# Fixed slot regions per expert, routing in rounds, and accumulating scatters in a mixture-of-experts kernel

**Profile.** The page is one execution under the profiler, slowest core; times in us unless marked ns, Lnnn a source line. Parts: engine busy times, 40 slices in busy tenths (PEclk is TensorE's granted clock), DMA queues, the critical chain, the costliest instruction groups (busy, mean ns, idle before and its releaser), DMA issues. The chain is left out here.

```text
span 1455.2 us, 29128 instructions
## 1 busy us (share of the span) xinstructions
PE 1269.1 (87%) x8576; PEld 1056.9 (73%) x8576; DVE 821.0 (56%) x2217; ACT 830.1 (57%) x2120; POOL 640.1 (44%) x645
## 2 busy tenths in 40 slices
PE   6967999999999999999999995208999999999930
PEld 3645777777777777777777765208999999999930
DVE  4772555555555545555555552307777777777737
ACT  4564766666666666666666653007666666666610
POOL 5626776766767676766777630250000000000034
PEclk9977999999999999999999996558999999999975
DMA  8003111011111111011111100236666666666314
GB/s 297 2 0 109 52 30 51 22 51 36 43 36 36 51 29 51 22 51 36 43 36 36 30 16 21 103 113 218 209 202 204 208 213 211 204 209 209 129 58 123
DMA packets 117091, 138.37 MB, mean 95 GB/s; under 512 B 7488, under 2 KB 102464, under 8 KB 117056
## 3 DMA queue, kind: packets, MB, share of 16 engines
q1 hardware_dynamic: 113984, 129.55, 27.8%
q0 software_dynamic: 3072, 8.39, 1.8%
HBM read 119.30 MB, written 18.61 MB: 95 GB/s over the span
## 5 line engine op out<-in xcount | busy, mean ns | idle before, releaser
L1118 DVE CUSTOM_DVE_ANT_0 ps<-ps,causal 128x256 f32<-128x256 f32 (+3 forms) x512 | 246.8, 510 | 216.8 <-PE ps L902 209.0
L989 ACT ACTIVATE probs<-ps,shift 128x256 f32<-128x256 f32 (+3 forms) x512 | 267.0, 529 | 133.1 <-DVE shift L1118 125.8
L1679 POOL DMA_INDIRECT y<-expert_rows,slots x32 | 31.5, 984 | 435.9 <-PEq L1649 426.4
L1516 PE MATMUL ps<-rowsT_high,w_high 128*128 128x256 f32 x736 | 211.3, 287 | 4.5 <-DVE w_low L1607 4.5
L1516 PE MATMUL ps<-rowsT_low,w_high 128*128 128x256 f32 x736 | 209.4, 285 | 0.0
L1516 PE MATMUL ps<-rowsT_high,w_low 128*128 128x256 f32 x736 | 209.3, 284 | 0.0
L901 PE MATMUL ps<-k_high,q_parts 128*128 128x256 f32 (+3 forms) x512 | 182.2, 369 | 2.4 <-POOL q_parts L1067 2.4
L924 PE MATMUL ps<-ident,probs 128*128 128x128 f32 x1280 | 181.7, 276 | 1.0 <-ACT probs L989 0.7
L1607 DVE TENSOR_TENSOR w_low<-w_raw,w_high 128x512 fp32r<-128x512 f32 x276 | 180.8, 685 | 0.0
L934 PE MATMUL ps<-probsT,v 128*64 128x256 f32 x1280 | 166.9, 389 | 0.9 <-DVE probsT L1135 0.5
L924 PEld LDWEIGHTS ps<-ident,probs 128*128 128x128 f32 x1280 | 144.3, 141 | 27.4 <-issue 18.8
(11 more groups left out here) (188 smaller groups left out, 2677.2 us busy)
## 6 DMA issues: line engine op xcount, KB each, us to landing
w_raw<-in_w SPq DMA_DIRECT2D x69, 1024.0 KB, 5.0
scales<-row_scales SPq DMA_DIRECT2D x128, 128.0 KB, 3.2
wq_raw<-in_wq SPq DMA_DIRECT2D x32, 256.0 KB, 2.7
rows<-slot_rows SPq DMA_DIRECT2D x23, 256.0 KB, 4.8
expert_rows<-result SPq DMA_DIRECT2D x23, 256.0 KB, 4.8
slot_rows<-zeros SPq DMA_DIRECT2D x5, 1024.0 KB, 10.5
wkv_raw<-in_wkv SPq DMA_DIRECT2D x16, 256.0 KB, 2.7
x<-in_x SPq DMA_DIRECT2D x4, 512.0 KB, 6.4
```

Source lines behind the costliest of these rows:

```text
L989: act.activation(probs[:, u % 2, h, 0:n], ps[:, SCORES + h, 0:n], ACT.Exp, bias=shift[:, u % 2, h:h + 1], scale=-1.0, accum_out=total[:, p ...
L1118: dve.tensor_tensor_reduce(bank, bank, causal[:, S - n:S], -float(HD) ** -0.5, -NEG, ALU.add, ALU.min, shift[:, u % 2, h:h + 1]).then_inc( ...
L1516: last = pe.matmul(ps[:, UP + m % 4, at:at + BLK], parts[x][a][:, par, c, m * P:(m + 1) * P], rowsT[b][:, par, c * BLK:(c + 1) * BLK], sta ...
```

**Starting point.**

| | before |
|---|---|
| time, median of 3 runs | 1458.06 us (1457.23 to 1459.01) |
| the profiled execution's own time | 1457.54 us |
| its span in the profile | 1455.2 us |
| TensorE busy | 1269.1 us (87%) |
| VectorE, ScalarE, GpSimd busy | 821.0, 830.1, 640.1 us |
| moved by DMA | 138.37 MB, mean 95 GB/s |
| indirect gathers of the combine stage | 32, mean 984 ns each, 0.30 us between two |

**Reference program.**

```python
def moe(h, gate_w, w1, w2, w3):          # E, F, TOPK = 8, 1024, 2;  T = 2048 tokens, width 256
    t = h.reshape(-1, hd)
    probs = softmax(t @ gate_w)
    topw, topi = top_k(probs, TOPK)
    topw = topw / sum(topw)
    combine = zeros((T, E)).at[arange(T)[:, None], topi].add(topw)
    up = einsum('th,ehf->etf', t, w1)
    gated = relu(up) * einsum('th,ehf->etf', t, w3)
    down = einsum('etf,efh->eth', gated, w2)
    return einsum('eth,te->th', down, combine)

h = z + attention(rmsnorm(z, ln1_w), ...)
ffn = h + moe(rmsnorm(h, ln2_w), ...)
out = x1 + layernorm(ffn)                 # x1: the first layer's output, z: layernorm(x1)
```

**Modification.** Each expert gets a fixed region of 2048 slots, and one spare block of 256 follows, so that the slot rows grow from 5888 to 16640. A slot row grows from 256 to 258 numbers: token number and share travel with it. Zero rows carry token numbers that lie past the real ones. Routing goes in four rounds of four tiles, and each round's eight scatters may start when its slots are known. A table names the region block that each expert block reads. In the expert stage ScalarE scales each result row by its share, and GpSimd adds the rows to the token rows in memory by two accumulating indirect transfers for each block; the token rows start as `z`, which routing stores there. The combine stage loads the sums with four plain transfers; `bn_aggr` takes the place of the hand-written variance, and ScalarE does the normalising. Unchanged lines and removed lines of routing are left out where the new ones say all.

```diff
-SLOTS = NBLK * BLK
+REGION = T // BLK
+SLOTS = E * T + BLK
+ROW = D + 2
...
-            sp.wait_ge(zeroed, 1)
-            fill = dram["slot_rows"].rearrange("(n p) d -> p n d", p=P)
-            rows = SLOTS // P
-            fills = 0
-            for n in range(0, rows, 8):
-                k = min(8, rows - n)
-                sp.dma_start(fill[:, n:n + k, :], zeros[:, 0:k * D].rearrange("p (n d) -> p n d", d=D)).then_inc(slots_zero, 16)
-                fills += 1
+            sp.wait_ge(zeroed, 2)
+            fill = dram["slot_rows"].rearrange("(n h p) d -> p n h d", h=BH, p=P)
+            fills = 1
+            for n in range(0, SLOTS // BLK, 13):
+                for h in range(BH):
+                    sp.dma_start(fill[:, n:n + 13, h], zeros[:, h].unsqueeze(1).to_broadcast([P, 13, ROW])).then_inc(slots_zero, 16)
+                    fills += 1
+            sp.dma_start(dram["sum_rows"][T:T + BLK].rearrange("(h p) d -> p h d", p=P), zeros[:, :, 0:D]).then_inc(slots_zero, 16)
...
+            sp.dma_start(dram["sum_rows"][0:T].rearrange("(t p) d -> p t d", p=P), keep["z"][:]).then_inc(z_stored, 16)
...
+            def exponential(r):
+                at = slice(r * ROUND, (r + 1) * ROUND)
+                act.wait_ge(shifted, r + 1)
+                act.activation(odds[:, at], odds[:, at], ACT.Exp).then_inc(odds_ready, 1)
+
+            for r in range(TT // ROUND):
+                root_mean_square(r)
             for r in range(TT // ROUND):
                 act.wait_ge(turned, r + 1)
                 if r >= 2:
@@ -1251,10 +1274,11 @@
                 for c in range(DC):
                     last = act.copy(tT[:, r % 2, c, :], ps[:, r % 2 * DC + c, :])
                 last.then_inc(turned_taken, 1)
-                if r + 2 < TT // ROUND:
-                    root_mean_square(r + 2)
-            act.wait_ge(shifted, 1)
-            act.activation(odds[:], odds[:], ACT.Exp).then_inc(odds_ready, 1)
+                if r >= 1:
+                    exponential(r - 1)
+                act.wait_ge(t_ready, (r + 1) * ROUND)
+                act.copy(t_rows[:, r * ROUND:(r + 1) * ROUND, 1, 0:D], t_rows[:, r * ROUND:(r + 1) * ROUND, 0, 0:D]).then_inc(copied, 1)
+            exponential(TT // ROUND - 1)
...
+            def rank(r):
+
+                pe.wait_ge(member_ready, r + 1)
+                at = slice(r * ROUND * E, (r + 1) * ROUND * E)
+                flat = member[:, r * ROUND:(r + 1) * ROUND, :].rearrange("p t e -> p (t e)")
+                pe.matmul(ps[:, BEFORE, at], before[:], flat, start=True, stop=True)
+                pe.matmul(ps[:, TOTAL, at], ones[:], flat, start=True, stop=True).then_inc(counted, 1)
+
+            pe.wait_ge(ones_set, 1)
             turn(0)
             for r in range(TT // ROUND):
-                if r + 1 < TT // ROUND:
-                    turn(r + 1)
                 pe.wait_ge(turned_taken, r + 1)
+                if r:
+                    pe.wait_ge(logits_taken, r)
                 for t in range(ROUND):
                     at = (r * ROUND + t) * E
                     for c in range(DC):
                         last = pe.matmul(ps[:, LOGITS, at:at + E], tT[:, r % 2, c, t * P:(t + 1) * P], gate[:, c, :],
                                          start=(c == 0), stop=(c == DC - 1))
                 last.then_inc(logits_in_psum, 1)
-
-            pe.wait_ge(ones_set, 1)
-            pe.wait_ge(member_ready, 1)
-            flat = member[:].rearrange("p t e -> p (t e)")
-            pe.matmul(ps[:, BEFORE, 0:TT * E], before[:], flat, start=True, stop=True)
-            pe.matmul(ps[:, TOTAL, 0:TT * E], ones[:], flat, start=True, stop=True).then_inc(counted, 1)
+                if r + 1 < TT // ROUND:
+                    turn(r + 1)
+                if r >= 1:
+                    rank(r - 1)
+            rank(TT // ROUND - 1)
...
-            pool.wait_ge(slots_ready, 1)
-            pool.wait_ge(t_ready, TT)
             for t in range(TT):
+                if t % ROUND == 0:
+                    pool.wait_ge(slots_ready, t // ROUND + 1)
+                    pool.wait_ge(copied, t // ROUND + 1)
                 for k in range(TOPK):
-                    pool.indirect_dma_start(dram["slot_rows"], bass.IndirectOffsetOnAxis(keep["slots"][:, k, t:t + 1], 0),
-                                            t_rows[:, t, :], None).then_inc(scattered, 16)
+                    pool.indirect_dma_start(dram["slot_rows"], bass.IndirectOffsetOnAxis(slots[:, k, t:t + 1], 0),
+                                            t_rows[:, t, k, :], None).then_inc(scattered, 16)
...
+            def shift_logits(r):
+                at = slice(r * ROUND, (r + 1) * ROUND)
+                dve.wait_ge(logits_in_psum, r + 1)
+                dve.tensor_copy(logits[:, at].rearrange("p t e -> p (t e)"), ps[:, LOGITS, r * ROUND * E:(r + 1) * ROUND * E])\
+                   .then_inc(logits_taken, 1)
+                dve.wait_ge(logits_taken, r + 1)
+                link(dve.tensor_reduce(largest[:, at], logits[:, at], AX.X, ALU.max))
+                dve.tensor_tensor(odds[:, at], logits[:, at], largest[:, at].unsqueeze(2).to_broadcast([P, ROUND, E]), ALU.subtract)\
+                   .then_inc(shifted, 1)
...
+            def choose(r):
+                tiles = range(r * ROUND, (r + 1) * ROUND)
+                at = slice(r * ROUND, (r + 1) * ROUND)
+                dve.wait_ge(odds_ready, r + 1)
+                link(dve.tensor_reduce(odds_sum[:, at], odds[:, at], AX.X, ALU.add))
+                link(dve.reciprocal(odds_sum[:, at], odds_sum[:, at]))
+                link(dve.tensor_tensor(prob[:, at], odds[:, at], odds_sum[:, at].unsqueeze(2).to_broadcast([P, ROUND, E]), ALU.mult))
+                for t in tiles:
+                    last = dve.max(best[:, t, :], prob[:, t, :])
+                link(last)
+                for t in tiles:
+                    last = dve.max_index(best_at[:, t, :], best[:, t, :], prob[:, t, :])
+                link(last)
+                link(dve.tensor_copy(best_id[:, at], best_at[:, at, 0:TOPK]))
+                ids = expert_ids[:].unsqueeze(1).to_broadcast([P, ROUND, E])
+                for k in range(TOPK):
+                    last = dve.tensor_tensor(chosen[k][:, at], ids, best_id[:, at, k:k + 1].to_broadcast([P, ROUND, E]), ALU.is_equal)
+                link(last)
+                dve.tensor_tensor(member[:, at], chosen[0][:, at], chosen[1][:, at], ALU.add).then_inc(member_ready, 1)
+                link(dve.tensor_tensor(pair_sum[:, at], best[:, at, 0], best[:, at, 1], ALU.add))
+                link(dve.reciprocal(pair_sum[:, at], pair_sum[:, at]))
+                dve.tensor_tensor(t_rows[:, at, :, D + 1], best[:, at, 0:TOPK], pair_sum[:, at].unsqueeze(2).to_broadcast([P, ROUND, TOPK]),
+                                  ALU.mult)
+
+            def place(r):
+
+                tiles = range(r * ROUND, (r + 1) * ROUND)
+                at = slice(r * ROUND, (r + 1) * ROUND)
+                dve.wait_ge(counted, r + 1)
+                for t in tiles:
+                    link(dve.tensor_tensor(count[:, t + 1, :], count[:, t, :], ps[:, TOTAL, t * E:(t + 1) * E], ALU.add))
+                link(dve.tensor_tensor(slot[:, at], count[:, at], ps[:, BEFORE, r * ROUND * E:(r + 1) * ROUND * E]
+                                       .rearrange("p (t e) -> p t e", e=E), ALU.add))
+                for k in range(TOPK):
+                    last = dve.tensor_tensor(picked[k][:, at], chosen[k][:, at], slot[:, at], ALU.mult)
+                link(last)
+                for k in range(TOPK):
+                    last = dve.tensor_reduce(slot_k[:, k, at], picked[k][:, at], AX.X, ALU.add)
+                link(last)
+                dve.tensor_copy(slots[:, :, at], slot_k[:, :, at]).then_inc(slots_ready, 1)
+
+            dve.wait_ge(loaded, 16 * len(loads))
+            dve.tensor_copy(count[:, 0, :], first_slot[:])
+            dve.tensor_copy(t_rows[:, :, :, D], token_ids[:].unsqueeze(2).to_broadcast([P, TT, TOPK]))
+            scale_rows(0)
+            for r in range(TT // ROUND):
+                shift_logits(r)
+                if r + 1 < TT // ROUND:
+                    scale_rows(r + 1)
+                if r >= 1:
+                    place(r - 1)
+                choose(r)
+            place(TT // ROUND - 1)
...
+            link(dve.tensor_tensor(nblocks[:], count[:, TT, :], first_slot[:], ALU.subtract))
...
+            dve.tensor_scalar(keep["block_region"][:], region[:], float(E * REGION), None, ALU.min)
...
+            def region_of(j):
+                at = keep["block_region"][0:1, j:j + 1] if isinstance(j, int) else keep["block_region"][0:1, bass.ds(j, 1)]
+                return sp.value_load(at, min_val=0, max_val=E * REGION)
+
             def load_rows(j, par):
-                sp.dma_start(rows[:, par], one(slot_rows[bass.ds(j, 1)])).then_inc(rows_loaded[par], 16)
```

(143 more changed lines are left out.)

104 lines of the change are left out of this document (39 added, 65 removed).

**Estimate beforehand.** Prediction: GpSimd's serial scatters bound routing, TensorE the experts, 32 gathers the combine stage. Routing 9 plus combine 26 minus experts 1 gives 34 us off 1458: 1424 us, range 1412 to 1439.

**Outcome.** The kernel now needs 2.5% less time.

| | before | after |
|---|---|---|
| time, median | 1458.53 us | 1422.11 us (1420.86 to 1422.74) |
| ratio, with its 95% interval | | 0.9749 (0.9732 to 0.9766) |
| the profiled execution's own time, and its span | 1457.54, 1455.2 us | 1422.13, 1420.3 us |
| attention ended, routing began | 891.22 us | 891.05 us |
| routing, up to the first matmul of the experts | 95.1 us | 86.8 us |

What follows compares the result with a forecast made beforehand.

Steps and rivals of the forecast that it cites:

- Combine: Combine stage: 32 gathers hold it; two accumulating scatters, four plain loads and four rounds of about 4.1 us save 26 us.
- Routing: Routing stage: the same 32 scatters at about 1.27 us each, the first starting earlier, near 922; gain 9 us.
- Experts: Expert stage: TensorE stays busy, scatters replace stores of the same size, ScalarE's scaling is small; 1 us allowed as cost.
- Fill: Zero fill under the first layer: grows from 6.0 to 17.2 MB, ends near 63 at 386 GB/s, costs nothing.
- The rival way to a slower kernel: Zero fill: 1032-byte rows at 110 GB/s last until about 173, delay attention some 70 us, about 1494 us; slower given 0.05.

**Why the prediction held, and where its terms were off.**

The change took the kernel from 1458.53 to 1422.11 us; 1424 had been predicted, in a range of 1412 to 1439. The main cause is the end of the kernel, the combine stage, which gave 23.7 of the 34.9 us between the two profiled spans. It gave them because two limits of nearly one length went together: GpSimd's 32 gathers (10.2 us of issues a round) and VectorE's arithmetic (9.4 us a round). With the gathers replaced by plain loads in the kernel before, and all arithmetic kept, the end of the kernel shortened by 10.4 us (time 1447.13 us). With statistics and normalising made shorter, and the gathers and the additions with shares kept, it became 1.9 us longer (time 1461.80 us, ratio 1.0020). With the gathers gone and all of the arithmetic shortened, it became 23.7 us shorter.

The prediction said that the gathers hold this stage, and that is half of the mechanism. With every gather gone VectorE's rounds still took 36.7 us, against 40.5 us before. The forecast came out because it counted the new rounds at their own length, about 4.1 us each, and the change shortened VectorE's work in the same stroke.

The parts of the end add up. From the last block's result to VectorE's first operation it takes 15.4 us before and 15.6 us after, so nothing is gained there. The rounds fell from 40.5 to 16.6 us in three steps that runs show, in this order: 3.8 us by waiting for no gathers (36.7 us with plain loads and the old arithmetic), 13.7 us by the additions with shares, which ScalarE's scaling and the transfers took over (23.0 us with these gone and the old normalising kept), and 6.4 us by `bn_aggr`, ScalarE's normalising and the interleaving (16.6 us).

Point by point:

- **Combine, 26 us predicted, 23.7 measured.** The four rounds were sized well (16.4 us predicted, 16.6 measured), though the parts given for a round, 1.8, 0.9 and 1.2 us, add up to 3.9 and not to 4.1. The way into them was too cheap: two accumulating scatters were priced at 2.5 us of issue by the plain ones and 4.5 us to land and pass on. They took 3.4 us and 6.4 us. It left less than 3 us for the plain loads, and from the first of them to the first statistics it was 4.1 us. In part this was made good, as the scatters start 1.6 us after the last result, where the gathers had started 3.9 us after it. A run whose scatters do not add showed 0.96 us an issue instead of 1.56, and the first statistics 2.0 us sooner after the last result. The Trainium skill, page "Perfetto Trace Analysis", section "DMA Instruction — SWDGE (GPSIMD)", says that the profiled interval of such an instruction ends when its descriptors are written, not when the data has moved; the trace agrees: the last accumulating scatter has an interval of 1.55 us, its data landed 3.9 us after its start, and the next stage's first load was issued 4.2 us after that.
- **Routing, 9 us predicted, 8.3 measured.** Its first scatter was put near 922 and started at 922.09. Of the 10.8 us won there, 1.8 were lost again between the last issue and the request of the experts' rows. The prediction had said that nothing else runs under the scatters, but three weight loads of 1 MB do. Before, they ran under the first scatters. Now they run under the last, and the last one lands 3.5 us after its start instead of 2.4, which is 1.1 of the 1.8 us. The other 0.7 us pass after the landing, where a register read was added; that the read is their cause was not tested. With the first scatter held until all four rounds were done, the same loads came long before the last scatter. It landed 2.4 us after its start again (scatters of the new routing clear of the loads took 2.4 to 3.4 us), and 5.3 us passed to the request instead of 6.3. The time of that run was 1442.08 us: the new routing without the overlap costs 11 us, and the overlap gives 19.
- **Experts, a cost of 1 us predicted, a gain of 2.8 measured.** The sign of this term was wrong. About 1.2 us are the first block, from the first matmul to the first result 20.5 us before and 19.3 after. TensorE's granted clock was back at 2.4 GHz 5.5 us after the first matmul before, and 3.1 us after it now; 2.4 us less at half the clock are 1.2 us (an estimate), all that the first block gained. How large this part came out is luck: in the four other runs with the new routing the clock came back 2.9 to 5.0 us after the first matmul, and the first block took 19.2 to 20.1 us. The rest is 0.07 us a block, 17.64 instead of 17.71. With the new routing but the old stores it was 17.60 us, so the missing stores do not explain it; the cause stays open.
- **Fill, free as predicted, but longer.** It was put at an end near 63 us. The slot rows' zeros had landed by 77 us and the last zeros by 81, as they ran at 291 GB/s and not at the 386 of before, with the DMA engines as busy. In four other runs with the same fill it was 234 to 252 GB/s and up to 91 us. Attention asks for its first weights at 108.80, so the room took it up. The rival way to a slower kernel, a fill at 110 GB/s, did not come; its direction was real.

The combine term came out 2.3 us too large, routing 0.7 too large, and the expert term 3.8 us too low, so that the sum (34 against 34.9 between the spans) is closer than its parts. That is luck: the errors have opposite signs.

**What to carry to other kernels.**

When two engines work side by side at nearly the same pace, the idle time between the rounds of one tells how near the other limit is. VectorE waited 3.0 us for gathers in 40.5 us: removing the gathers alone gave 3.8 us there, and shortening VectorE's work alone gave nothing. Start a serial row of issues as soon as the first of its addresses is known, even where computing them in rounds lengthens the chain: here 11 us longer, 19 us back. Look for what other transfers the earlier row then meets: here its last landing came 1.1 us later with weight loads under it. And price a stage that ends on a scatter by its landing and handover, not by its issue: 2.3 and 4.2 us against 1.55 here.

**What the runs showed of the hardware.**

- An accumulating scatter of 128 rows of 1 KB takes GpSimd 1.56 us to issue, a plain one 0.96 us, and 0.30 us lie between two. In the expert stage the adding cost nothing: 44 of the 46 ran beside TensorE, and a block took 17.64 us with the addition and 17.65 without.
- After the last plain scatter of the expert stage 5.6 us passed from the issue's end until the next stage's first load was issued, after an accumulating one 6.4 us. Of these, 1.4 and 2.3 us passed until the data had landed and 4.2 us from there in both. After a plain store from SyncE the data landed 2.1 us after the store's start, and the next stage's first load followed 0.4 us later. From the last result to that load it was 3.2 us with the store, 9.4 with plain scatters and 11.5 with accumulating ones.
- Scatters issued while three loads of 1 MB were in flight landed up to 8.2 us after their start, where those clear of such loads took 2.4 us with rows of 1024 bytes and 2.4 to 3.4 us with rows of 1032. The issues themselves stayed at 0.96 to 0.97 us.
- Zeros written as rows of 1032 bytes at a pitch of 1032 bytes moved at 291 GB/s in one run and at 234 to 252 GB/s in four others, as rows of 1024 at 382 GB/s (18 to 30 us of the kernel before), all with a DMA share above 1.0. No run here changed the row length alone. The Trainium skill, page "DMA: Bandwidth & Descriptors", section "How a descriptor splits into AXI transactions", splits a descriptor into transactions of 256 bytes and has one that starts off such a boundary pay, when it reads, for the bytes ahead of it too. An estimate by that page, its reading rule applied to these writes, gives five pieces to a row at such a pitch where an aligned one has four, 1.25 times as many. The traces agree in direction only: 382 over 291 is 1.3, and 382 over 234 is 1.6, so that by this estimate about half of the loss in the slowest run has another cause, which stays open.
- The executions profiled here began routing between 888.8 and 893.0 us, though the kernels differ little ahead of it. Differences of a few us between single profiled spans say little here, and stages have to be compared.
